# The gate of a fused attention and FP4 feed-forward block: Tanh and the gating product read PSUM directly

### What does this kernel compute?

```python
xn = _layernorm(x)                                  # x: (16, 512, 128)
# attention: 16 heads of 8, 4 heads of K and V, rope, softmax, Wo
scores  = einsum('bthd,bshd->btsh', q, k) * scale
context = einsum('btsh,bshd->bthd', softmax(scores, axis=2), v)
# feed-forward, every operand quantised in blocks of 16 to FP4 values
gate = fp4_linear(xn, w_gate)                       # 128 -> 352
y    = fp4_linear(xn, w_up)                         # 128 -> 352
h    = jax.nn.silu(gate) * y
ffn  = fp4_linear(h, w_down)                        # 352 -> 128
return x + context @ Wo.T + bo + ffn
```

### Which lines change?

ScalarE's copy of the gate to `gs` is gone, and `gs` with it. Tanh reads the gate in `misc`, and so does VectorE's product. The unit behind a gate therefore waits for the semaphore of the product (`s_u`) in place of the copy's. On VectorE the product now comes first in its slot, ahead of the odd slot's own unit and its maximum; at the old place, behind the own unit, VectorE would have waited for a unit that waits for the product.

```diff
-        gs = sb("gs", [P, 2, FF])
...
+        def emptied(kind):
+
+            return s_u if kind == "gate" else taken[kind]
+
...
                             if n + k == DOWN[0]:
-                                pe.wait_ge(taken[prev[0]], nth(prev))
+                                pe.wait_ge(emptied(prev[0]), nth(prev))
                             down(i - 1, DOWN.index(n + k))
...
                             if prev and u[0] != "outT" and bank(u[0], u[1]) is misc:
-                                pe.wait_ge(taken[prev[0]], nth(prev))
+                                pe.wait_ge(emptied(prev[0]), nth(prev))
...
                 elif kind == "gate":
                     gate(act, s_u, TT * b + k - 1)
-                    nc.scalar.copy(gs[:, k % 2, :], misc[:, 0:FF]).then_inc(taken[kind], 1)
+                    nc.scalar.activation(th[:, k % 2, :], misc[:, 0:FF], ACT.Tanh,
+                                         scale=0.5).then_inc(s_tanh, 1)
...
-            def squash(u):
-                kind, b, k = u
-                act.wait_ge(taken["gate"], nth(u))
-                nc.scalar.activation(th[:, k % 2, :], gs[:, k % 2, :], ACT.Tanh,
-                                     scale=0.5).then_inc(s_tanh, 1)
...
                     if n in us and us[n][0] in ("mT", "xnT", "xqT", "gate", "up", "hT", "outT"):
                         take(us[n])
-                        if us[n][0] == "gate":
-                            squash(us[n])
...
                     nc.vector.scalar_tensor_tensor(gt[:, k % 2, :], th[:, k % 2, :], 1.0,
-                                                   gs[:, k % 2, :], ALU.add,
+                                                   misc[:, 0:FF], ALU.add,
                                                    ALU.mult).then_inc(s_u, 1)
...
+                    if n % 2 and n - 1 in us and us[n - 1][0] == "gate":
+                        take(us[n - 1])
                     if n % 2 and n in us and us[n][0] != "gate":
                         take(us[n])
                     if "B" in st and n % 2:
                         maximum(i + 1, n - 1)
-                    if n % 2 and n - 1 in us and us[n - 1][0] == "gate":
-                        take(us[n - 1])
```

### What does the profiler show before the change?

One profiled execution on the slowest core, in us unless ns is written; L12 is line 12 of the kernel. 1 busy time (PEld: TensorE's weight loads), 2 busy tenths in 40 slices (PEclk: granted clock), 3 DMA queues, 4 the chain that ended last, 5 costly groups with the idle time before them and its releaser, 6 DMA issues.

```text
span 1110.8 us, 22029 instructions
## 1 busy us (share of the span) xinstructions
PE 1025.9 (92%) x5161; PEld 364.9 (33%) x5161; DVE 873.1 (79%) x1193; ACT 704.5 (63%) x1384; POOL 680.6 (61%) x928
## 2 busy tenths in 40 slices
PE   2389999999999989999899999999899999999996
PEld 1023333333333333333233333333233333333332
DVE  6697998887979869797688978798697978988530
ACT  0006676766767656676666757676576767677693
POOL 5453758576575827757385775848467585846272
PEclk8568999999999989999899999999899999999998
DMA  6110111111011110101111010111101111110000
GB/s 228 57 43 34 43 46 38 50 30 64 19 56 41 43 47 26 58 28 51 44 32 63 24 58 30 46 51 37 52 21 52 39 47 52 39 48 12 12 13 31
DMA packets 33100, 50.12 MB, mean 45 GB/s; under 512 B 10624, under 2 KB 19072, under 8 KB 32960
## 3 DMA queue, kind: packets, MB, share of 16 engines
q1 hardware_dynamic: 32960, 48.61, 13.3%
HBM read 33.66 MB, written 12.58 MB: 42 GB/s over the span
## 4 chain that ended last, share of the span: by engine, by line
PE 57%; POOL 14%; DVE 12%; issue 11%; DMA 2%; POOLq 2%; ACT 2%; SPq 1%; DVEq 1%; ACTq 0%
PE cps L553 15%; PE scT L541 14%; PE sc L528 13%; DVE negm L751 6%; PE misc L518 4%; PE misc L493 4%; POOL qs L902 3%; DVE gt L778 2%; PE misc L501 2%; POOL qp L897 2%; POOL qs L914 2%; POOL xn L931 2%; POOL xn L933 2%; POOLq L303 1%; PE misc L507 1%
## 5 line engine op out<-in xcount | busy, mean ns | idle before, releaser
L751 DVE TENSOR_REDUCE negm<-sc 128x2 f32<-128x1024 f32 x512 | 607.1, 1211 | 125.7 <-PE sc L528 123.5
L654 ACT ACTIVATE probs<-scT 128x512 f32<-128x512 f32 x960 | 521.1, 594 | 241.1 <-PE scT L541 219.8
L528 PE MATMUL sc<-K,Q 72*128 72x512 bf16 x1024 | 357.6, 393 | 33.4 <-DMA K<-k_scr 24.3
L541 PE MATMUL scT<-Q,K 75*128 75x512 bf16 x960 | 370.1, 388 | 14.5 <-issue 12.2
L553 PE MATMUL cps<-probs,V 128*32 128x512 f32 x2048 | 276.4, 612 | 0.5 <-ACT probs L654 0.5
L541 PEld LDWEIGHTS scT<-Q,K 75*128 75x128 bf16 x960 | 94.5, 98 | 269.2 <-ACT probs L654 180.9
L528 PEld LDWEIGHTS sc<-K,Q 72*128 72x128 bf16 x1024 | 99.1, 99 | 153.1 <-DVE negm L751 52.2
L927 POOL TENSOR_TENSOR xn<-xn,xst 128x512 f32<-128x512 f32 x16 | 16.9, 1058 | 125.9 <-DVE xst L825 125.9
L931 POOL TENSOR_TENSOR hh<-hh,hmag 128x704 f32<-128x704 f32 x32 | 54.1, 1692 | 55.6 <-DVE hmag L710 55.4
L553 PEld LDWEIGHTS cps<-probs,V 128*32 128x32 f32 x2048 | 40.5, 108 | 107.0 <-ACT probs L654 93.5
L942 POOL TENSOR_TENSOR hh<-gt,up 128x352 f32<-128x352 f32 x64 | 59.5, 929 | 25.8 <-ACT up L635 23.8
(11 more groups left out here) (113 smaller groups left out, 1123.1 us busy)
## 6 DMA issues: line engine op xcount, KB each, us to landing
Q<-q_scr SPq DMA_DIRECT2D x64, 288.0 KB
q_scr<-qp SPq DMA_DIRECT2D x48, 128.0 KB
K<-k_scr SPq DMA_DIRECT2D x96, 48.0 KB
x_all<-x SPq DMA_DIRECT2D x16, 256.0 KB, 5.2
rep<-d_scr SPq DMA_DIRECT2D x16, 256.0 KB, 3.3
out<-ob SPq DMA_DIRECT2D x16, 256.0 KB, 2.1
k_scr<-kp SPq DMA_DIRECT2D x16, 96.0 KB, 1.8
ksin<-kk SPq DMA_DIRECT2D x16, 64.0 KB, 2.9
```

The source lines that it names most:

```text
L528: nc.tensor.matmul(sc[:, q % NS, :], Q[0:KC, par, h, t * P:t * P + P], K[0:KC, par, h // GH, :], start=True, stop=True).then_inc(s_sc, 1)
L541: nc.tensor.matmul(transposed(b, e), K[0:KM, par, g, c * P:c * P + P], Q[0:KM, par, GH * g + j, :], start=True, stop=True).then_inc(s_scT, 1)
L654: nc.scalar.activation(probs[:, e % NP, :], transposed(b, e), ACT.Exp, scale=SCALE).then_inc(s_exp, 1)
L751: nc.vector.tensor_reduce(negm[:, g, col:col + 2], sc[:, q % NS:q % NS + 2, :], AX.X, ALU.max, negate=True).then_inc(s_max, 1)
```

### How long did it take before?

| | |
|---|---|
| time, median of 3 runs | 1120.65 us (1116.2 to 1124.06) |
| span of the profiled execution | 1110.8 us |
| TensorE busy | 1025.9 us, 92% |
| VectorE busy | 873.1 us, 79% |
| ScalarE busy | 704.5 us, 63% |
| GpSimd busy | 680.6 us, 61% |
| mean granted TensorE clock | 0.955 |
| chain of waits that ended last | PE 57%, POOL 14%, DVE 12%, issue 11% |

### What happened to the run time?

The kernel now needs 14.4% more time.

The changed kernel takes 1279.92 us (1274.54 to 1284.52, 4 runs) against 1120.16 us (1116.2 to 1124.06, 4 runs): ratio 1.144, 95% interval 1.1396 to 1.1484. It is 160 us slower.

The account below looks back on a forecast made before the run. TensorE was taken to bound the kernel. Stalls less regained waits, 4.4 us in each of 14 batches (62 us), plus 5 of small waits, less 2 in the last batches: 65 us on 1120.65, so 1186 us, range 1163 to 1208.

Parts of the forecast that it names:

- the direction: Whole kernel: the change makes it slower, chance 0.94; same 0.03, faster 0.03.
- TensorE bounds the kernel, ScalarE does not, so the copies bring little: TensorE busy 92%, ScalarE 63%; dropping 64 copies removes 29 us of ScalarE, for which TensorE was never seen waiting long.
- The gates in slots 12 and 16 stall: TensorE waits for VectorE's product, 2.45 us before qrot and 3.05 us before v, in each of batches 0 to 13.
- Behind the other gates, in slots 2 and 6, the next unit waits only a little: Next unit a pair of slots away: for gate 6 the product ends near 482.7, ahead of the up matmul at 483.2.
- TensorE's waits for `mp`: TensorE's 1.13 us wait for mp behind v comes back, since GpSimd's chain goes on meanwhile: 1.1 us less per batch.
- Small waits, since VectorE's new order moves its maxima back: At gates 2 and 6, VectorE's maxima move 0.5 us back; the small waits may add 5 us in all.
- The sum is waits, minus what comes back: Whole kernel: stalls and small waits, less what comes back, add 65 us to 1120.65, giving 1186 us.

### Why the direction was right and the size wrong

The main cause: TensorE, which bounds the kernel, now waits 28 times, about 2.9 us each, until VectorE's product has read the gate's PSUM bank, and 24 of the 28 are followed by a stretch at half the clock. The waits cost 81.1 us, and the low clock, which made the same matmuls 102.3 us longer, cost more. With only the idle time filled by extra matmuls the kernel took 1191.36 us; without them 1279.92; before the change 1116.97 to 1120.16.

- *TensorE bounds the kernel, ScalarE does not, so the copies bring little.* Right. TensorE was 92% busy. With the copies kept, but the bank held until the product and the product first in its slot, the kernel took 1292.48 us, about 1% more than without the copies (ratios 1.1543 and 1.144). Even that 1% shows mostly as TensorE's busy time, 9.4 us longer there, where the clock fell to 0.50 behind all 28 waits.
- *The gates in slots 12 and 16 stall, since qrot and v stand in the same pair and VectorE reaches the product only after the scales of the hidden tile and a maximum, or the tile's rounding constants (`hmag`), a maximum and a context copy.* Right. The sizes came out close: forecast 2.45 and 3.05 us, measured 2.75 and 3.04 us on average, 81.1 us for the 28 against 77 forecast. For slot 12 this was luck in part. Of the 14 waits ahead of qrot 12 were 2.86 or 2.87 us, one 2.30 and one 1.88, and the small operation among the scales (44 columns), counted at its old 0.20 us, took 1.16 or 1.17, 0.61 and 0.19 us ahead of them. So up to 1 us of each wait came from an operation that had grown slow, and without it the wait would have been near 1.9 us. The way to read this ahead of time was to lay VectorE's program order, from the last piece that is tied to TensorE, beside the moment at which the next unit used to start.
- *Behind the other gates, in slots 2 and 6, the next unit waits only a little.* Right: the up units waited 0.3 us for the product in all.
- *TensorE's waits for `mp`, GpSimd's bf16 parts of the row maxima, are hidden by the new stalls, 1.1 us a batch.* Right in size: they fell from 14.3 to 1.4 us. But with VectorE's new order alone, and no wait for the product, they also fell to 1.6 us, so it isn't the stall alone that hides them.
- *Small waits, since VectorE's new order moves its maxima back, cost about 5 us.* Low for the order alone: with nothing else changed it cost 1.24% (14.6 us between medians). Its profile, of an execution 11 us above the median, shows 5.9 us more of such waits, 6.3 us more of gaps without a named cause, and TensorE busy 17.7 us longer at a lower clock; how the 14.6 us divide stays open.
- *The sum is waits, minus what comes back: 65 us, so 1186.* This is the step that failed. It priced a wait at its own length and left out what the idle time does to the granted clock. TensorE's busy time rose from 1025.9 to 1128.2 us for the same 5161 matmuls. In the profiled executions the whole is then: waits 81.1, less 12.9 for `mp`, plus 102.3 of slower matmuls = 170.5 us, of a span longer by 171.7.
- *That the clock is caused by the idle time* is shown, not argued: five extra matmuls in each wait put the mean clock from 0.873 to 0.951 and gave 88.6 us back, though they free nothing and TensorE still started qrot and v behind the product. With v moved four slots away from its gate, so that only the 14 waits ahead of qrot were left, the clock was 0.912, the time 1209.01 us, and TensorE's busy time 45.5 us shorter, 3.3 us for each wait that went.

The trace of the kernel before had already shown the price. It has three gaps of TensorE in which it waits for nothing that the profile shows ("issue"), and one reads, with what follows it (start, duration, engine, line, tiles):

```profile
397.38 0.81 PE L528 MATMUL sc<-K,Q 72*128 72x512 bf16 x3
401.86 1.03 PE L541 MATMUL scT<-Q,K 75*128 75x512 bf16 x2 [3.67 <-issue]
402.69 1.06 PE L486 MATMUL misc<-ident,xn 128*128 128x128 f32 x4
403.68 1.94 PE L553 MATMUL cps<-probs,V 128*32 128x512 f32 x8
405.54 0.61 PE L541 MATMUL scT<-Q,K 75*128 75x512 bf16 x1
```

and in windows of 2 us of the same kernel (the granted clock is the third figure from the end):

```profile
402.00:404.00 2.00, 2.00 (x10) 1.18 (x13) 0.00 (x0) 1.21 (x3) 0.91 (x5) 0.50 0.25 90
...
408.00:410.00 2.00, 2.00 (x5) 0.82 (x3) 1.94 (x3) 1.19 (x2) 0.00 (x0) 0.50 0.03 7
410.00:412.00 2.00, 2.00 (x11) 0.41 (x11) 1.09 (x4) 0.95 (x2) 0.00 (x0) 0.73 0.00 0
```

After 3.67 us of idle TensorE the context group took 1.94 us instead of 1.06, and the clock was at 0.50 until about 411. Nine microseconds at half the clock do the work of 4.5, so this gap cost roughly 4.5 us beyond its length. The other two, of 4.83 and 3.68 us, were followed by about 4 and 5 us at 0.50; taken together the three cost some 3.1 us each beyond their length, an estimate from these rows. With that price for each of 28 gaps (87 us) the sum would have been 1186 + 87 = 1273, far nearer to 1280 than 1186 was; what the changed kernel paid was 102.3 / 28 = 3.7 us. The same trace also held a shorter gap, in the last batches:

```profile
1045.92 1.43 PE L541 MATMUL sc<-Q,K 75*128 75x512 bf16 x3 [2.11 <-DVE negm L751]
...
1047.00:1049.00 2.00, 2.00 (x10) 1.09 (x12) 0.00 (x0) 0.95 (x3) 0.00 (x0) 0.50 0.00 0
```

So these rows did show that an idle time shorter than the forecast 2.45 and 3.05 us can have a low clock behind it. How often it does they could not say; the trace after shows 24 of 28.

The Trainium skill, "TensorE: Matmul & The Clock Gate", section "HAM oscillation — how this bites in real kernels", describes a kernel in which TensorE waits some 3 to 5 us for a transfer between short groups of matmuls: the clock falls again in each wait and every group starts slow. The waits here are at the lower end of that or below it (1.88 to 3.24 us), and the trace shows the same pattern for 24 of the 28 (clock 0.50 from 574 to 582 us, and again from 590 to 598).

### What carries over to other kernels?

A PSUM bank is set free by its last reader. Before you drop a copy out of a shared bank, look up which engine reads last afterwards, what stands ahead of that read in the engine's program, and which matmul wants the bank next; the copy here cost 0.45 us on an engine with time to spare and bought nearly 3 us of TensorE. Where TensorE bounds the kernel, price a new wait of some microseconds at its length plus the stretch of low granted clock behind it, read from an existing gap in the trace; here that more than doubled the bill. Read the durations of VectorE's small operations at their new neighbours too: one of 44 columns grew from 0.20 to 1.17 us and made up a third of the wait behind it. A unit moved to a slot where the bank is free again takes both parts away (v four slots later: 71 us back). Extra matmuls in the waits took away the low clock and not the wait (88.6 us back); useful ones in their place were not tried.

### What did the runs show of the hardware?

- Idle times of TensorE of 2.87 and 3.09 us were each followed by a stretch of about 9 us at a granted clock of 0.50, with TensorE busy all the time. Idle times of nearly the same length don't all do it: of the 28, four of 2.86 us were followed by a clock of 1.00, others of 2.86 us by 0.50. With the waits filled so that at most 0.9 us stayed idle, the clock behind every one of them read 1.00.
- Shorter idle times can do it as well. With v four slots later TensorE waited eleven times for 1.01 to 1.24 us for VectorE's maxima; behind five of these the clock read 0.50 for about 3 us, behind the other six 1.00. What separates them no run tested.
- Tanh took 0.46 us on the gate in PSUM and 0.50 us on its SBUF copy. The product took 0.50 to 0.52 us in all 64 cases with the gate in PSUM. With both operands in SBUF it took 0.51 us at least and 0.65 us on average, in 15 of 64 cases 0.98 us or more, each time beside an operation of GpSimd. So reading PSUM slowed neither.
- A small operation of VectorE on 44 columns, 0.20 us before, took 1.16 or 1.17 us ahead of 12 of the 14 products of slot 12 in the changed kernel, beside a multiply of GpSimd, and in the case shown both ended at the same time (570.54 and 570.51). With VectorE's new order alone it was as slow in 12 batches, in the kernel before in one of 14 (1.05 us). No run tested what makes it slow:

```profile
569.24 1.27 POOL L986 TENSOR_TENSOR ctxn<-ctxn,rep 128x512 f32<-128x512 f32 x1 [0.36 <-POOL ctxn L983]
569.37 1.17 DVE L696 TENSOR_SCALAR hst<-hst 128x44 f32<-128x44 f32 x1
```
